# Scores of two pairs of heads always back to back, the placings and the MLP's first two chunks gathered ahead of them

### Which function is being tuned?

```python
qkv = h @ W_qkv + b_qkv
q, k, v = split(qkv)                                   # (8, 16, 256, 18) each
attn = jax.nn.softmax(einsum('bhld,bhmd->bhlm', q * D ** -0.5, k), axis=-1)
o = einsum('bhlm,bmhd->blhd', attn, v).reshape(b, l, c)
x = x + gate_msa * (o @ W_proj + b_proj)
...
x = x + gate_mlp * (gelu(_modulate(_layernorm(x), ...) @ W_fc1 + b_fc1) @ W_fc2 + b_fc2)
```

### What was edited?

On TensorE alone the order of issue inside a round changes. The placing `put` 2 and the features `by_feature` 2 move ahead of `scores` 2, `put` 7 moves ahead of `scores` 4, and `layer_fc1` 1 moves ahead of `scores` 6. Each even `scores` is now directly followed by the odd one. The lists of the other engines stay as they were. As banks are taken in TensorE's order, some of the work lands in other banks and follows another previous user.

```diff
                     put(t, 1)
                     put(t, 5)
-                    scores(t, 2)
                     put(t, 2)
                     by_feature(t, 2)
+                    scores(t, 2)
                     scores(t, 3)
                     beside(r, 1)
                 if m is not None:
...
                 if t is not None:
                     put(t, 6)
                     put(t, 3)
+                    put(t, 7)
                     scores(t, 4)
-                    put(t, 7)
                     scores(t, 5)
                 if m is not None:
                     if m >= 2 * NB:
                         gate(m)
                     layer_fc1(m, 0)
+                    layer_fc1(m, 1)
                 if t is not None:
                     scores(t, 6)
-                if mlp:
-                    layer_fc1(m, 1)
-                if t is not None:
                     scores(t, 7)
                 if mlp:
                     layer_fc1(m, 2)
```

### Where does the old version spend its time?

How to read it: one execution, slowest core, us unless ns; L and a number is a source line. 1 busy time by engine, 2 the same in 40 slices (tenths; PEclk the granted TensorE clock), 3 DMA queues, 4 the chain that set the end, 5 groups by cost and what they waited for, 6 DMA issues and landing times.

```text
span 1985.1 us, 35011 instructions
## 1 busy us (share of the span) xinstructions
PE 1743.6 (88%) x14072; PEld 1469.3 (74%) x14072; DVE 1048.3 (53%) x2213; ACT 867.3 (44%) x1692; POOL 294.6 (15%) x673
## 2 busy tenths in 40 slices
PE   5987888889888888798899999999988899999998
PEld 4646766667666767677777777777776799999998
DVE  2146755667566765466665655665555442242222
ACT  1155444553455444545544555434445342243322
POOL 2032333334443353000000000000000000000000
PEclk8688999998999999899998989989998899999999
DMA  9200000000001100000010200000001600200001
GB/s 242 72 2 9 8 7 7 2 7 8 27 6 47 34 7 2 7 8 7 7 32 14 67 14 20 20 20 20 7 14 53 210 10 10 70 9 8 16 28 30
DMA packets 40877, 58.99 MB, mean 30 GB/s; under 512 B 5000, under 2 KB 34595, under 8 KB 40720
## 3 DMA queue, kind: packets, MB, share of 16 engines
q1 hardware_dynamic: 40720, 56.77, 10.4%
HBM read 48.88 MB, written 7.48 MB: 28 GB/s over the span
## 4 chain that ended last, share of the span: by engine, by line
PE 67%; DVE 12%; ACT 11%; issue 8%; POOL 1%; DMA 1%; SPq 0%; POOLq 0%; DVEq 0%; ACTq 0%
PE bank L443 23%; PE bank L771 17%; PE bank L745 4%; PE bank L647 4%; ACT pT L1376 4%; DVE mx L1751 3%; PE bank L682 3%; PE bank L716 3%; PE bank L462 3%; DVE g_lo L1800 2%; ACT g_hi L1390 2%; PE bank L430 2%; PE bank L767 2%; ACT gf L1390 2%; PE bank L701 1%
## 5 line engine op out<-in xcount | busy, mean ns | idle before, releaser
L1800 DVE TENSOR_TENSOR g_lo<-gf,g_hi 128x512 fp32r<-128x512 f32 (+1 forms) x240 | 155.7, 658 | 360.9 <-ACT gf L1390 360.6
L1390 ACT ACTIVATE g_hi<-bank 128x512 fp32r<-128x512 f32 (+1 forms) x240 | 133.5, 556 | 392.7 <-PE bank L443 391.4
L1751 DVE TENSOR_REDUCE mx<-bank 128x2 f32<-128x512 f32 x384 | 243.6, 679 | 36.4 <-PE bank L682 36.1
L1376 ACT ACTIVATE pT<-bank 128x512 f32<-128x512 f32 x384 | 197.2, 616 | 51.0 <-PE bank L701 50.4
L771 PE MATMUL bank<-w_hi,g_hi 128*128 128x288 f32 x576 | 181.1, 314 | 0.0
L1141 POOL TENSOR_TENSOR rstd<-var_eps,mhalf 128x2 f32<-128x2 f32 x48 | 37.8, 787 | 940.2 <-DVE var_eps L1709 940.2
L771 PE MATMUL bank<-w_lo,g_hi 128*128 128x288 f32 x576 | 174.2, 302 | 0.0
L771 PE MATMUL bank<-w_hi,g_lo 128*128 128x288 f32 x576 | 173.9, 302 | 0.0
L1359 ACT ACTIVATE stack_q<-bank 119x512 fp32r<-119x512 f32 x96 | 57.2, 596 | 259.8 <-PE bank L647 259.7
L682 PE MATMUL bank<-stack_k,stack_q 54*128 54x256 f32 x768 | 102.0, 336 | 55.4 <-ACT stack_q L1359 36.1
L443 PE MATMUL bank<-h_hi,w_hi 128*128 128x256 f32 x432 | 138.1, 320 | 0.0
(11 more groups left out here) (318 smaller groups left out, 4746.8 us busy)
## 6 DMA issues: line engine op xcount, KB each, us to landing
gates<-gate_rows SPq DMA_DIRECT2D x72, 144.0 KB, 3.3
w_raw<-in_L_cond_w SPq DMA_DIRECT2D x3, 1296.0 KB
w_raw<-in_L_cond_w SPq DMA_DIRECT2D x3, 1152.0 KB
x_raw<-in_L_cond_w SPq DMA_DIRECT2D x2, 1296.0 KB
x<-in_x SPq DMA_DIRECT2D x1, 2304.0 KB, 17.0
x_raw<-in_L_cond_w SPq DMA_DIRECT2D x2, 1152.0 KB
out_x<-x SPq DMA_DIRECT2D x8, 288.0 KB, 2.5
wrot<-in_L_cond_W SPq DMA_DIRECT2D x1, 2268.0 KB
```

The costliest lines, as they stand in the source:

```text
L1376: nc.scalar.activation(pT[:, g % 2, h % HG, :], d.t[:, :], ACT.Exp, scale=SCALE).then_inc(d.drained, 1)
L1390: last = nc.scalar.activation(dst[:, 2 * k:2 * k + n, :].rearrange("p m s -> p (m s)"), d.t[:, 0:n * S], ACT.Gelu_apprx_tanh)
L1751: v.tensor_reduce(mx[:, hd, p, :], d.t[:, :].rearrange("p (j s) -> p j s", j=TT), AX.X, ALU.max, negate=True)\
L1800: v.tensor_tensor(lo, f, f32(hi), ALU.subtract).then_inc(g_ready, 1)
```

### How long did it take before?

| | before |
|---|---|
| median of 3 | 1976.1 us (1973.72 to 1976.23) |
| profiled execution | 1986.86 us, its span 1985.1 us |
| PE busy | 1743.6 us (88%) |
| DVE busy | 1048.3 us (53%) |
| ACT busy | 867.3 us (44%) |
| mean granted TensorE clock | 0.934 |
| share of the chain that ended last | PE 67%, DVE 12%, ACT 11%, issue 8% |

### Faster or slower?

Change in run time: -1.1%.

The change made the kernel faster by about 1%: the median is 1957.13 us (11 executions, 1946.33 to 1970.2) against 1976.23 us of the kernel before beside it (11 executions, 1966.75 to 1985.72), a ratio of 0.989 with a 95% interval of 0.9859 to 0.9921. I had forecast 1970 us.

A forecast was written before the change was run, and what follows sets the result against it. TensorE was taken to set the pace until the transpose of the maxima, which waits for VectorE's last maxima. 12 x 0.3 + 11 x 0.1 = 5 us, perhaps 1 or 2 more at lower clock, gave 1970 us, between 1958 and 1982.

The forecast's parts named there:

- about 0.3 us a round: Net gain left per round once most of the freed TensorE time fails to reach the end; counted for 12 rounds.
- Two waits go, 1.3 us a round: TensorE's waits before scores 2 (0.84 us) and scores 4 (0.48 us) get filled, giving about 1.3 us a round.
- Three fewer switches between scores and other work, perhaps 0.3 us a round: On TensorE, fewer changes between scores and other products add perhaps 0.3 us a round.
- The chunk can start only 0.4 us earlier, since VectorE's split holds it: VectorE's split of the MLP's input moves little, so the first MLP chunk starts only about 0.4 us earlier.
- The third move gives back 0.1 to 0.2 us a round: Scores 6 come one chunk later, so VectorE bunches maxima 6 and 7 behind the second chunk, losing 0.1 to 0.2 us.
- 0.1 us in the Householder rounds: In early rounds the Householder chain releases VectorE late whatever TensorE does, so only 0.1 us is counted in each of 11.
- 5 us for the same list: Forecast total gain over the rounds: 12 x 0.3 + 11 x 0.1 = 5 us.

### Why the prediction had the direction right and the size wrong

**The main cause.** In a round TensorE places the features of q and k (the placings), multiplies them for two heads at a time (the scores, pairs 0 to 7), does the first product of the MLP in chunks and transposes the row maxima of the scores. The kernel became faster by 1.1% because two moves, the third placing of q with the third group of features ahead of the scores of pair 2, and the last placing of k ahead of those of pair 4, make TensorE ready for the MLP's first chunk 1.2 to 1.3 us earlier in a round. Of this 0.74 us arrives where the chunk has to wait for VectorE, and all of it where other products stand ahead of the chunk. With these two moves alone the kernel took 0.9877 of the time before (0.9841 to 0.9913); with the third alone, the MLP's second chunk ahead of the scores of pair 6, it took 1.0003 (0.9978 to 1.0028). In round 19, at the full clock, the stretch from the start of the round to the first chunk went from 13.96 to 12.67 us: 0.67 us of that is TensorE's busy time (11.80 to 11.13) and the other 0.62 us its idle time.

**The step that failed.** The forecast let about 0.3 us a round through, since the chunk would start only 0.4 us earlier and the third move would give 0.1 to 0.2 us back. Measured at the full clock, a round became 0.85 us shorter where VectorE's split of the MLP's input holds the chunk (rounds 13 to 16) and 1.4 us where gate products stand ahead of it (rounds 17 to 23). The split does hold the chunk, as forecast; the term built on it was too small by half, it did not apply in seven rounds, and the third move gave 0.1 us instead of taking it.

**"Two waits go, 1.3 us a round": too much.** The wait of 0.84 us before the scores of pair 2 and that of 0.48 us before those of pair 4 did go, but 0.62 us came back before the following placing, which needs VectorE's low part of the features. TensorE arrives earlier and VectorE, which has to do the maxima of pair 2 first, does not. Where the split holds the chunk, another 0.47 us came back there. So TensorE's idle time up to the chunk fell only from 2.15 to 2.00 us in round 14, and from 2.16 to 1.54 in round 19. The forecast also took both waits out of the 36.1 us for which TensorE waits for ScalarE's copy over the span; those before pair 4 are listed apart from them, with 12.1 us.

**"Three fewer switches between scores and other work, perhaps 0.3 us a round": about three times too small, and more than the waits brought.** A pair of scores that stands alone is costly. In the kernel before, products that use 108 or 128 rows of the array start 0.12 us apart. The four products of a pair of scores (L682) take 0.44 us until the next placing (L647) starts, and the second product of that starts 0.22 us behind the first instead of 0.12:

```profile
1025.60 0.51 PE L682 MATMUL bank<-stack_k,stack_q 54*128 54x256 f32 x4 [0.84 <-ACT stack_q L1359]
...
1026.04 0.19 PEld L647 LDWEIGHTS bank<-qk_hi,place 108*128 108x128 f32 x1
1026.04 0.39 PE L647 MATMUL bank<-qk_hi,place 108*128 108x256 f32 x1
1026.26 0.29 PE L647 MATMUL bank<-qk_lo,place 108*128 108x256 f32 x1
1026.38 0.28 PE L647 MATMUL bank<-qk_hi,place 108*128 108x256 f32 x1
```

Where no wait of TensorE went with it, joining two pairs saved 0.37 us: with the third move alone the stretch from chunk to transpose had 6.15 instead of 6.52 us of busy time. Up to the chunk of round 14 the first move alone saved 10.11 - 9.91 = 0.20 us of busy time and the second alone 10.11 - 9.79 = 0.32 us; there waits went and came as well, and how much of it is the joining alone no run separates. The whole change saves 0.59 + 0.38 = 0.97 us of busy time in round 14. The scores use 54 rows of the array at a time, from row 0 and from row 64 in turn, and the placings 108 rows. The Trainium skill, TensorEngine Tiling (Array Packing), Key Properties, says that "Changing tiling mode (not just tile) drains the TensorE". The trace agrees with a cost at such a border, with the 0.22 us beside the usual 0.12; that it is a drain no run here shows. At the border the placing's weight load (PEld) and its product start together, at 1026.04 us, where other loads start one product ahead; whether that late load or a drain makes the price stays open.

**"The chunk can start only 0.4 us earlier, since VectorE's split holds it": the limit was right, the size was not.** The split is VectorE's preparation of the high and low parts of the MLP's input. I took the split's end as fixed and counted only TensorE's lag behind it. It lagged by 979.16 - 978.79 = 0.37 us in round 14. But the split itself ended 0.42 us earlier in the round (11.47 instead of 11.89 us from its start), because VectorE's short waits for features and transposes inside that stretch went too. The last operation of the split, first before, then after:

```profile
978.32 0.47 DVE L1732 SCALAR_TENSOR_TENSOR h_c<-h_c,neg_h,hf_c 96x256 fp32r<-96x256 f32 x1
```

```profile
963.82 0.47 DVE L1730 SCALAR_TENSOR_TENSOR h_c<-h_c,neg_h,hf_c 96x256 fp32r<-96x256 f32 x1
```

The chunk came 0.74 us earlier, and there TensorE waited 0.47 us for the split. So of 1.2 us of TensorE's gain VectorE let 0.74 through. With the second move alone, which leaves the split where it was, the chunk came only 0.31 us earlier in that round and TensorE waited 0.49 us for the split: there the forecast bound of 0.4 us held.

**What I left out: in seven rounds the split is hidden.** In the rounds of the third block the gate products stand between the scores of pair 5 and the chunk and need no split. There the whole 1.29 us arrives. With these products put behind the chunk, TensorE again waits 0.46 us and the transpose comes at 20.62 us into the round instead of 20.10.

**"The third move gives back 0.1 to 0.2 us a round": wrong in sign.** The stretch from the chunk to the transpose became 7.42 us instead of 7.53 with the second chunk ahead of the scores of pair 6 as the only change. I put two pairs of maxima and a subtraction behind the second chunk, which is what happens, but that chunk also ends earlier, as no pair of scores stands before it any more, and this is worth slightly more.

**"0.1 us in the Householder rounds" (the rounds from 1, in which a chain of Householder steps runs along): too small.** Round 8, at the full clock in both, has 15.32 + 7.40 us instead of 15.61 + 7.51, so 0.4 us. TensorE's other savings of that round went into waiting for the Householder chain, whose product waited 2.5 instead of 1.2 us in it, and 40.0 instead of 25.7 us over the span.

**The sum.** Per round 0.85 us in rounds 13 to 16 and 1.4 in 17 to 23, where I had 0.3; 0.4 in the ten rounds from 1 where I had 0.1; about 1.4 us in round 12 (14.32 us to the chunk with the third move alone and 12.92 with the whole change, both at the full clock) and 1.9 us in round 11 (22.00 and 20.08 us to the chunk). Round 11 was at a lower clock in both (0.77 and 0.75 in that stretch), so its 1.9 us are less certain, and the 0.4 us of the Householder rounds are carried over from round 8. The sum of these is 4 x 0.85 + 7 x 1.4 + 10 x 0.4 + 3.3 = 20.5 us, an estimate at the full clock, against a measured difference of medians of 19.1 us. The forecast of 1970 us had 5 us for the same list.

**The granted clock is not the cause, but it blurs every comparison.** The change ran at a mean clock of 0.937 over 11 executions, the kernel before at 0.937 (29 executions) and 0.940 (15) beside the experiments. The product of span and mean clock fell from 1855 to 1831 us, so the gain is there with the clock roughly taken out. The profiled pair, at 0.943 after and 0.934 before, shows 40.6 us instead of 19: between 850 and 1510 us of the span the kernel after had 0.98 of the full clock and the kernel before 0.95. Filling the two gaps of the kernel before with unneeded products raised its mean clock to 0.943, yet its time was 0.9979 of before (0.9956 to 1.0002). The first move alone lowered the mean clock to 0.931 and took 1.0021 of the time (1.0002 to 1.004), although round 14, at the full clock, was 0.46 us shorter up to the chunk. Why that order of work is granted less clock stays open; no run was made for it.

### What carries over to other kernels?

Where products that use part of the array's rows stand between full-height ones, ask what each lone group costs and gather the groups, even where no wait is saved: here a gathered group gave 0.37 us of TensorE's busy time where it was isolated, and 0.20 and 0.32 us where waits changed as well. Whether that shortens the kernel depends on the engine that comes next, for of the 0.37 us the round kept 0.11. When a wait of one engine is filled, ask which engine is next behind it and how far behind, for that gap bounds the gain, and look for rounds in which other work hides it. Before two traces are compared, compare their granted clocks, and take the sizes from the same round at the full clock in both.

### What did the runs show of the hardware that was not expected?

Three groups of four score products, joined with their neighbours, made TensorE's busy time 0.97 us shorter in round 14 with the same products, 0.37 us for the one that was isolated. TensorE's mean granted clock changed with the order of work in ways that the idle time alone does not tell: with 1.1 us a round of added products in the gaps it was 0.943, without them 0.937, and with one gap of 0.84 us filled by useful work and a new one of 0.62 us behind it 0.931.
